# The written-out order of a two-layer kernel re-made: empty places, lags per engine, two combines

## The chip, the cores and the metric

One core of a Trainium2 chip runs the whole program in one launch. The metric is the device time of an execution in microseconds; the kernel before has a median of 3406.33 us over three runs.

## The reference, cut to what matters

The input is (8, 512, 256) in float32: 8 batches of 512 tokens with 256 channels. Four sub-layers follow each other, each closed by a residual and a layer norm:

```
x = layernorm(x + mamba(x))      # 512 inner channels x 16 states, a recurrence over the 512 tokens
x = layernorm(x + moe0(x))       # shared SwiGLU of width 704, and 16 experts of width 176, 4 per token
x = layernorm(x + ssm(x))        # 256 channels x 16 states, a recurrence with constant decay
x = layernorm(x + moe1(x))       # 8 experts of width 512, 2 per token
```

In `mamba` the recurrence is `h = h * exp(delta * A) + delta * B * x` and `y = sum(h * C)` over the 16 states; in `ssm` it is `h = h * sigmoid(A) + x * delta`, summed over the states.

## The kernel before

**Two streams of pieces.** The work is cut into small pieces, and one list, `ORDER`, tells all engines in which order to take them. One stream holds the *mixers*: `("m", b)` is the Mamba layer of batch b, `("s", b)` the second layer's recurrence. A Mamba mixer has 32 scan units `u`, one per two states of a block of 128 channels; an `s` mixer has 16 units `su`. Between the units lie its other pieces: the front of the next mixer (`in`, `xpj`, `dt`, `plus`, or `xp`, `sdl`), the gate `z`, the row loads `rows`, the product `uu`, and the back of the mixer before (`out` or `cy` and `so`, the layer norm `ln`, the turning `tr`, the router `rt`, the dispatch `dsp`, the scatter `sc` of the tokens to their experts' blocks). The *combines* `cb` gather a batch's rows from the experts' output, weigh and add them, and close with a norm.

**A scan unit** goes like this. GpSimd multiplies two states' inputs into the ring `ub` (L782; the ring has 4 slots, and a slot is free when TensorE has summed it); VectorE scans both (L1095, for `s` L1092) and multiplies by C (L1099); GpSimd adds the pair (L790); TensorE adds it into the bank `y_ps` (L1339, for `s` L1347), two units later in the list; VectorE takes a bank of four units (L1108, L1112, L1114).

**The other stream** is the feed-forward work, in 18 *stages*: `("sh", b)` is the shared expert of batch b (12 sub-tiles), `("f0", g)` and `("f1", g)` are the experts of a group of one or two batches (31 or 47, and 30 or 46 sub-tiles). A stage takes its sub-tiles one place after the other in the list `SUBS`, which also has *empty places*, 5 ahead of each stage. The piece `("f", i)` does a software-pipelined step, and each engine has another sub-tile in it: at place i SyncE loads the tokens `xs` of the block at i+5 (L699 waits for its scatter, L705 loads), the gate-up weights of i+3 (L721) and the down weights of i (L735), and stores the output of i-4 (L744, L749); TensorE turns the hidden tile of i-1 (L1468) and the tokens of i+2 (L1476), multiplies gate-up of i+1 (L1492 shared, L1499 experts) and down of i-2 (L1512, L1519); ScalarE takes the tanh of i (L890), copies the turned tiles (L897) and the output of i-3 (L883); VectorE gates i (L1061, L1068), and for a shared stage it adds the output of i-3 (L1078). At an empty place the same step runs with those sub-tiles absent.

**The planner** `merged` deals the two streams into `ORDER` by a cost per piece for VectorE and TensorE (`COST`, `SUB_COST`): a feed-forward piece is next when TensorE's planned time is at least 1.7 us behind VectorE's and the piece isn't `late`. An empty place costs nothing. A place may be dealt only when the stage of the sub-tile five places on has its needs met (`LOOK` is 5): its router for a shared stage, all its scatters for an expert stage. A combine may be dealt when its experts' stage is done.

```
if f_ok and (not m_ok or (t_pe <= t_dve + -1.7 and not late)):
...
place = {p: n + LAG.get((engine, p[0]), 0) for n, p in enumerate(ORDER)}
return sorted(ORDER, key=place.get)
```

**Lags.** Each engine runs `ORDER` in its own version: `LAG` adds to the number of a kind of piece on one engine, and a stable sort follows. Each engine's queue is served in order, so a piece that waits holds all that follow it there. The mixers' order `MIXERS`, the order of the stages and all waits are written from these tables; the instructions of a piece are the same wherever it stands.

Of the kernel before, what the change touches and what calls it, by code (L numbers as in the profile page):

```python
# [13 lines left out]
ACT = mybir.ActivationFunctionType  # L14
# [6 lines left out]
CB = DI // P  # L21
# [5 lines left out]
Q1 = 2  # L27
# [12 lines left out]
def blocks_of(layer, g):  # L40

    rows = len(GROUPS[layer][g]) * L * CHOSEN[layer]
    return (rows + EXPERTS[layer] * (P - 1)) // P
# [12 lines left out]
LOOK, GAP, GAT_RING = 5, 5, 3  # L56
# [18 lines left out]

MIXERS = [('m', 0), ('m', 1), ('m', 2), ('m', 3), ('m', 4), ('s', 0), ('m', 5), ('m', 6), ('s', 1), ('s', 2), ('m', 7), ('s', 3), ('s', 4), ('s', 5), ('s', 6), ('s', 7)]
F_STAGES = [('sh', 0), ('f0', 0), ('sh', 1), ('sh', 2), ('f0', 1), ('sh', 3), ('sh', 4), ('f0', 2), ('f1', 0), ('sh', 5), ('sh', 6), ('f0', 3), ('f1', 1), ('sh', 7), ('f0', 4), ('f1', 2), ('f1', 3), ('f1', 4)]

Sub = namedtuple("Sub", "kind stage n q first last")


def stage_subs(stage):
    kind, g = stage
    if kind == "sh":
        return [Sub(kind, stage, n, t, t == 0, t == SH_TILES - 1) for n in range(2) for t in range(SH_TILES)]
    if kind == "f0":
        return [Sub(kind, stage, n, 0, True, True) for n in range(blocks_of(0, g))]
    return [Sub(kind, stage, n, q, q == 0, q == Q1 - 1) for n in range(blocks_of(1, g)) for q in range(Q1)]


SUBS, STAGE_END, STAGE_START = [], {}, {}
for _stage in F_STAGES:
    SUBS += [None] * GAP
    STAGE_START[_stage] = len(SUBS)
    SUBS += stage_subs(_stage)
    STAGE_END[_stage] = len(SUBS) - 1
SUBS += [None] * GAP
# [38 lines left out]

COMBINES = {('m', 4): [(0, 0)], ('m', 5): [(0, 1)], ('m', 6): [(0, 2)], ('m', 7): [(0, 3), (1, 0)], ('s', 3): [(0, 4)], ('s', 4): [(0, 5)], ('s', 5): [(0, 6), (1, 1)], ('s', 6): [(0, 7), (1, 2)], ('s', 7): [(1, 3), (1, 4)]}


def mixer_pieces():  # L140
    out = front(MIXERS[0])[:-2] + [("rows", MIXERS[0], 0, w, p) for p in range(4) for w in "bc"]
    for i, mixer in enumerate(MIXERS):
# [17 lines left out]
        if i:  # L160
# [4 lines left out]
            put(sent, at, (16 if kind == "m" else 5) if MIXERS[i - 1][0] == "m" else at + 3)  # L165
        put([p for layer, cb in COMBINES.get(mixer, ()) for p in combine(layer, cb)], 2 if kind == "m" else 7, 15 if kind == "m" else 13)
        if i + 1 < len(MIXERS):
            nxt = MIXERS[i + 1]
            ps = front(nxt)
            if kind == "s":  # L170
                put(ps, 0 if nxt[0] == "m" else 12, 13)
            elif nxt[0] == "s":
                put(ps, 17, 30)
            else:
                put(ps[:CB + 2], 20, 28)
                put(ps[CB + 2:-2], 28, 32)
                put(ps[-2:], UM, UM + 1)
            for p in range(4):
                for w in "bc":
                    used = (29 + p + (w == "c")) if kind == "m" else 14 + p  # L180
                    after[min(used, n - 1)].append(("rows", nxt, 0, w, p))
# [6 lines left out]
    for b in range(BATCH):  # L188
# [4 lines left out]

COST = {"u": (3.22, 0.91), "su": (2.6, 1.38), "in": (3.52, 2.2), "xpj": (0.2, 3.6), "dt": (0.0, 0.9), "plus": (1.2, 0),
        "z": (1.4, 1.38), "out": (0.8, 5.25), "tr": (0.1, 1.0), "ctr": (0.1, 1.0), "so": (1.4, 1.8), "xp": (0.1, 1.8),
# [4 lines left out]
def merged():  # L200
# [32 lines left out]
    while i < len(mix) or j < len(SUBS):  # L233
        m_ok = i < len(mix) and needs_of_mix(mix[i]) < j
        need = needs_of_sub(j) if j < len(SUBS) else None
        f_ok = j < len(SUBS) and need < i
        late = f_ok and need >= 0 and done_at[need] + 8.17 > t_dve
        assert m_ok or f_ok, (mix[i] if i < len(mix) else None, j, sub_at(j + LOOK))
# [20 lines left out]

LAG = {("DVE", "cy"): 1, ("DVE", "cb"): 1, ("PE", "u"): 2, ("SP", "f"): 2, ("SP", "cb"): 3}  # L260

# [1336 lines left out]
```

## Time and profile before

| | before |
|---|---|
| median of 3 runs | 3406.33 us (3402.55 to 3406.95) |
| the profiled execution, its own time | 3410.06 us |
| its span, first to last instruction | 3408.3 us |
| mean granted TensorE clock | 0.854 of full speed |
| busy: TensorE, VectorE, GpSimd, ScalarE | 2601.1, 2287.0, 1636.4, 1127.6 us |

Busy times are unions of an engine's instructions; the rest of the span is that engine's idle time. "PE" is TensorE's matmuls and "PEld" its weight loads, DVE is VectorE, ACT ScalarE, POOL GpSimd and SP SyncE. The profile was taken on one execution, 3.73 us above the median of the runs.

### The profile page before, as it was taken

How to read it: one execution, taken by the hardware profiler on the slowest of the kernel's cores; microseconds unless marked ns; L12 is line 12 of the kernel's file. 1: busy time of each engine (PE TensorE's matmuls, PEld its weight loads, DVE VectorE, ACT ScalarE, POOL GpSimd, SP SyncE). 2: the span in 40 equal slices, each digit the busy share in tenths (PEclk: the TensorE clock that was granted, in tenths of full speed). 3: DMA queues.
4: the chain of work that ended last, by engine and by line, in shares of the span. 5: the costliest groups of instructions: out<-in, count | busy, mean ns of one | idle time of the engine just before them, and what ended most of it. 6: DMA issues, size and time to landing. Idle time of an engine off the chain costs nothing. (4 is left out here: it accounts for less than half of the span.)

```text
span 3408.3 us, 32798 instructions
## 1 busy us (share of the span) xinstructions
PE 2601.1 (76%) x8218; PEld 1443.3 (42%) x8218; DVE 2287.0 (67%) x3764; ACT 1127.6 (33%) x2228; POOL 1636.4 (48%) x1063
## 2 busy tenths in 40 slices
PE   4555778654777878878877898778798878888986
PEld 1124345332454534544444345534364433344554
DVE  5987879784788667987974568865636464646333
ACT  3342353421544313435441134432222222312232
POOL 4766456556465356456455445564504352433110
PEclk6667889767989889888998898889889888988898
DMA  5523455224556436756733257746556665657686
GB/s 177 184 81 123 130 170 182 69 77 135 178 178 199 156 112 198 240 175 216 244 131 129 94 183 226 250 165 210 181 188 201 210 200 195 219 203 240 207 293 232
DMA packets 318089, 611.97 MB, mean 180 GB/s; under 512 B 35280, under 2 KB 163408, under 8 KB 317648
## 3 DMA queue, kind: packets, MB, share of 16 engines
q1 hardware_dynamic: 299472, 559.53, 49.9%
q0 software_dynamic: 18432, 50.36, 4.4%
q8 instruction: 70, 1.15, 0.1%
q14 instruction: 115, 0.94, 0.1%
HBM read 509.08 MB, written 100.66 MB: 179 GB/s over the span
## 5 line engine op out<-in xcount | busy, mean ns | idle before, releaser
L782 POOL TENSOR_TENSOR ub<-u_buf,b_rows 128x1024 f32<-128x1024 f32 x256 | 603.9, 2361 | 535.0 <-PE y_ps L1339 519.3
L1499 PE MATMUL gu_ps<-gu_w,tx 128*128 128x352 f32 (+1 forms) x1604 | 730.9, 583 | 17.6 <-DMA gu_w<-gu_in 17.0
L1095 DVE TENSOR_TENSOR_SCAN da<-da,ub 128x512 f32<-128x512 f32 x512 | 625.9, 1222 | 121.4 <-POOL ub L782 72.8
L1519 PE MATMUL o_ps<-dn_w,tx 88*128 88x256 f32 (+1 forms) x1604 | 459.0, 412 | 72.3 <-issue 70.7
L868 ACT ACTIVATE da<-delta,par 128x512 f32<-128x512 f32 x512 | 346.0, 690 | 426.9 <-DVE ub L1099 425.6
L1339 PE MATMUL y_ps<-ub,par 128*128 128x512 f32 x512 | 330.4, 735 | 161.0 <-POOL ub L790 107.7
L1519 PEld LDWEIGHTS o_ps<-dn_w,tx 88*128 88x128 f32 (+1 forms) x1604 | 332.0, 210 | 266.3 <-issue 208.8
L790 POOL TENSOR_TENSOR ub<-ub 128x512 f32<-128x512 f32 x256 | 328.3, 1283 | 178.8 <-DVE ub L1099 178.4
L897 ACT COPY tx<-gu_ps 128x512 f32<-128x512 f32 (+1 forms) x426 | 218.4, 513 | 568.9 <-PE gu_ps L1476 380.1
L1061 DVE SCALAR_TENSOR_TENSOR tanh_f<-tanh_f,gu_ps 128x256 f32<-128x256 f32 (+1 forms) x497 | 187.6, 377 | 305.1 <-ACT tanh_f L890 303.6
L1499 PEld LDWEIGHTS gu_ps<-gu_w,tx 128*128 128x128 f32 x1604 | 305.6, 212 | 182.7 <-issue 126.1
L1099 DVE TENSOR_TENSOR ub<-da,c_rows 128x512 f32<-128x512 f32 x512 | 353.9, 691 | 17.6
L1092 DVE TENSOR_TENSOR_SCAN ub<-da,ub 128x512 f32<-128x512 f32 x256 | 296.3, 1204 | 99.0 <-POOL ub L782 93.8
L1468 PE MATMUL gu_ps<-par,h 128*88 128x128 f32 (+1 forms) x802 | 172.1, 299 | 236.7 <-DVE h L1068 236.3
L824 POOL DMA_INDIRECT xs_dram<-xg,slots x192 | 187.4, 976 | 305.1 <-DVE slots L1231 217.3
L840 POOL DMA_INDIRECT gat<-ys_dram,slots x192 | 185.4, 966 | 230.6 <-DMA ys_dram<-yo 126.9
L1347 PE MATMUL y_ps<-ub,par 128*16 128x512 f32 x512 | 255.7, 635 | 47.8 <-DVE ub L1092 47.8
L890 ACT ACTIVATE tanh_f<-gu_ps 128x256 f32<-128x256 f32 (+1 forms) x497 | 176.9, 357 | 321.0 <-PE gu_ps L1492 193.7
L1468 PEld LDWEIGHTS gu_ps<-par,h 128*88 128x88 f32 (+1 forms) x802 | 95.0, 141 | 426.3 <-issue 406.8
L1492 PE MATMUL gu_ps<-xgT,gu_w 128*128 128x256 f32 x768 | 200.7, 412 | 39.5 <-DMA gu_w<-sgu_in 31.6
L1339 PEld LDWEIGHTS y_ps<-ub,par 128*128 128x128 f32 x512 | 108.7, 227 | 256.7 <-POOL ub L790 127.7
L883 ACT COPY yo<-o_ps 128x256 f32<-128x256 f32 x302 | 111.5, 369 | 317.6 <-PE o_ps L1519 310.8
(145 smaller groups left out, 3009.4 us busy)
## 6 DMA issues: line engine op xcount, KB each, us to landing
dn_w<-dn_in SPq DMA_DIRECT2D x401, 256.0 KB, 4.3
gu_w<-gu_in SPq DMA_DIRECT2D x198, 512.0 KB, 4.6
gu_w<-gu_in SPq DMA_DIRECT2D x203, 352.0 KB, 3.9
xs<-xs_dram SPq DMA_DIRECT2D x302, 128.0 KB, 3.9
ys_dram<-yo SPq DMA_DIRECT2D x302, 128.0 KB, 3.9
b_rows<-bc_dram SPq DMA_DIRECT2D x64, 512.0 KB, 6.4
c_rows<-bc_dram SPq DMA_DIRECT2D x64, 512.0 KB, 6.4
gu_w<-sgu_in SPq DMA_DIRECT2D x48, 512.0 KB, 4.9
```

Of the source, the lines that this page charges most:

```text
L782: nc.gpsimd.tensor_tensor(ub[:, v % UNIT_RING], src.to_broadcast([P, 2, L]), rows[what][:, slot], ALU.mult).then_inc(bx_done, 1)
L790: nc.gpsimd.tensor_tensor(x[:, 0], x[:, 0], x[:, 1], ALU.add).then_inc(paired, 1)
L868: nc.scalar.activation(da[j][:], delta[:, c], ACT.Exp, scale=neg_a[:, c, s:s + 1]).then_inc(da_done, 1)
L897: nc.scalar.copy(tx[:, i % TX_RING].rearrange("p a k n -> p (a k n)")[:, lo:hi], bank[:, lo:hi]).then_inc(t_drained, 1)
L1092: nc.vector.tensor_tensor_scan(x, da[j][:, s:s + 1].to_broadcast([P, L]), x, 0.0, ALU.mult, ALU.add).then_inc(bank_free, 1)
L1095: link(nc.vector.tensor_tensor_scan(da[j][:], da[j][:], x, 0.0, ALU.mult, ALU.add))
L1099: nc.vector.tensor_tensor(x, da[j][:], rows["c"][:, slot, j], ALU.mult).then_inc(bank_free, 1)
L1339: nc.tensor.matmul(y_ps[:], ident, ub[:, v % UNIT_RING, 0], start=(k % 4 == 0), stop=(k % 4 == 3)).then_inc(reduced, 1)
L1347: nc.tensor.matmul(y_ps[0:NST, :], onecol[:, NST - 1 - st:2 * NST - 1 - st], ub[:, v % UNIT_RING, j], start=(k == 0 and j == 0), stop=(k = ...
L1468: last = nc.tensor.transpose(bank[0:n, j * P:(j + 1) * P], h[:, no % H_RING, j * n:(j + 1) * n], ident)
L1499: last = nc.tensor.matmul(bank[:, 0:n], tx[:, (first - 2) % TX_RING, 1, k], w[:, k * n:(k + 1) * n], start=(k == 0), stop=(k == KD - 1))
L1519: last = nc.tensor.matmul(o_ps[:, 0:D], tx[0:rows_n, (i - 1) % TX_RING, 0, j], w[0:rows_n, j * D:(j + 1) * D], start=(s.first and j == 0), ...
```

## The change

Only the tables that shape the list are changed; no piece's instructions are. The number of empty places ahead of each of the 18 stages becomes a number of its own: 0 ahead of sh 3, f1 0, sh 5, sh 7, f0 4 and f1 2, 9 ahead of sh 2, 3 ahead of f0 1, and 5 as before elsewhere. `stage_subs` can cut a stage into parts (all its limits are None, so none is cut). The combine of layer 1's batch 0 moves from mixer `m 7` to `s 2`, and that of batch 2 from `s 6` to `s 7`. The planner's constants and the windows of some pieces within a mixer change slightly, and `LAG` gets other and more entries.

```diff
--- before.py
+++ after.py
@@ -73,27 +73,34 @@
 
 
 
-MIXERS = [('m', 0), ('m', 1), ('m', 2), ('m', 3), ('m', 4), ('s', 0), ('m', 5), ('m', 6), ('s', 1), ('s', 2), ('m', 7), ('s', 3), ('s', 4), ('s', 5), ('s', 6), ('s', 7)]
-F_STAGES = [('sh', 0), ('f0', 0), ('sh', 1), ('sh', 2), ('f0', 1), ('sh', 3), ('sh', 4), ('f0', 2), ('f1', 0), ('sh', 5), ('sh', 6), ('f0', 3), ('f1', 1), ('sh', 7), ('f0', 4), ('f1', 2), ('f1', 3), ('f1', 4)]
+MIXERS = [("m", 0), ("m", 1), ("m", 2), ("m", 3), ("m", 4), ("s", 0), ("m", 5), ("m", 6), ("s", 1), ("s", 2), ("m", 7), ("s", 3), ("s", 4), ("s", 5), ("s", 6), ("s", 7)]
+
+F_STAGES = [
+    ("sh", 0, None, None, 5), ("f0", 0, None, None, 5), ("sh", 1, None, None, 5),
+    ("sh", 2, None, None, 9), ("f0", 1, None, None, 3), ("sh", 3, None, None, 0),
+    ("sh", 4, None, None, 5), ("f0", 2, None, None, 5), ("f1", 0, None, None, 0),
+    ("sh", 5, None, None, 0), ("sh", 6, None, None, 5), ("f0", 3, None, None, 5),
+    ("f1", 1, None, None, 5), ("sh", 7, None, None, 0), ("f0", 4, None, None, 0),
+    ("f1", 2, None, None, 0), ("f1", 3, None, None, 5), ("f1", 4, None, None, 5),
+]
 
 Sub = namedtuple("Sub", "kind stage n q first last")
 
 
-def stage_subs(stage):
-    kind, g = stage
+def stage_subs(kind, g, lo, hi):
+    stage = (kind, g)
     if kind == "sh":
         return [Sub(kind, stage, n, t, t == 0, t == SH_TILES - 1) for n in range(2) for t in range(SH_TILES)]
     if kind == "f0":
-        return [Sub(kind, stage, n, 0, True, True) for n in range(blocks_of(0, g))]
-    return [Sub(kind, stage, n, q, q == 0, q == Q1 - 1) for n in range(blocks_of(1, g)) for q in range(Q1)]
-
-
-SUBS, STAGE_END, STAGE_START = [], {}, {}
-for _stage in F_STAGES:
-    SUBS += [None] * GAP
-    STAGE_START[_stage] = len(SUBS)
-    SUBS += stage_subs(_stage)
-    STAGE_END[_stage] = len(SUBS) - 1
+        return [Sub(kind, stage, n, 0, True, True) for n in range(blocks_of(0, g))[lo:hi]]
+    return [Sub(kind, stage, n, q, q == 0, q == Q1 - 1) for n in range(blocks_of(1, g))[lo:hi] for q in range(Q1)]
+
+
+SUBS, STAGE_END = [], {}
+for _kind, _g, _lo, _hi, _gap in F_STAGES:
+    SUBS += [None] * _gap
+    SUBS += stage_subs(_kind, _g, _lo, _hi)
+    STAGE_END[_kind, _g] = len(SUBS) - 1
 SUBS += [None] * GAP
 SUB_NO, _n = {}, 0
 for _i, _s in enumerate(SUBS):
@@ -134,7 +141,7 @@
 
 
 
-COMBINES = {('m', 4): [(0, 0)], ('m', 5): [(0, 1)], ('m', 6): [(0, 2)], ('m', 7): [(0, 3), (1, 0)], ('s', 3): [(0, 4)], ('s', 4): [(0, 5)], ('s', 5): [(0, 6), (1, 1)], ('s', 6): [(0, 7), (1, 2)], ('s', 7): [(1, 3), (1, 4)]}
+COMBINES = {("m", 4): [(0, 0)], ("m", 5): [(0, 1)], ("m", 6): [(0, 2)], ("m", 7): [(0, 3)], ("s", 3): [(0, 4)], ("s", 4): [(0, 5)], ("s", 5): [(0, 6), (1, 1)], ("s", 6): [(0, 7)], ("s", 2): [(1, 0)], ("s", 7): [(1, 2), (1, 3), (1, 4)]}
 
 
 def mixer_pieces():
@@ -163,17 +170,17 @@
             at = 15 if kind == "m" else 2
             put([p for p in ps if p[0] != "sc"], 0, at)
             put(sent, at, (16 if kind == "m" else 5) if MIXERS[i - 1][0] == "m" else at + 3)
-        put([p for layer, cb in COMBINES.get(mixer, ()) for p in combine(layer, cb)], 2 if kind == "m" else 7, 15 if kind == "m" else 13)
+        put([p for layer, cb in COMBINES.get(mixer, ()) for p in combine(layer, cb)], 2 if kind == "m" else 3, 16 if kind == "m" else 13)
         if i + 1 < len(MIXERS):
             nxt = MIXERS[i + 1]
             ps = front(nxt)
             if kind == "s":
                 put(ps, 0 if nxt[0] == "m" else 12, 13)
             elif nxt[0] == "s":
-                put(ps, 17, 30)
+                put(ps, 18, 29)
             else:
                 put(ps[:CB + 2], 20, 28)
-                put(ps[CB + 2:-2], 28, 32)
+                put(ps[CB + 2:-2], 28, 33)
                 put(ps[-2:], UM, UM + 1)
             for p in range(4):
                 for w in "bc":
@@ -191,7 +198,7 @@
     return out
 
 
-COST = {"u": (3.22, 0.91), "su": (2.6, 1.38), "in": (3.52, 2.2), "xpj": (0.2, 3.6), "dt": (0.0, 0.9), "plus": (1.2, 0),
+COST = {"u": (3.22, 0.91), "su": (2.6, 1.38), "in": (3.56, 2.2), "xpj": (0.2, 3.6), "dt": (0.0, 0.9), "plus": (1.2, 0),
         "z": (1.4, 1.38), "out": (0.8, 5.25), "tr": (0.1, 1.0), "ctr": (0.1, 1.0), "so": (1.4, 1.8), "xp": (0.1, 1.8),
         "sdl": (1.0, 2.0), "cy": (0.8, 1.0), "ln": (2.21, 0), "rt": (2.56, 0.8), "dsp": (2.5, 0.3), "cb": (1.59, 0)}
 SUB_COST = {"sh": (1.0, 3.27), "f0": (0.55, 3.0), "f1": (1.01, 3.35), None: (0.0, 0.0)}
@@ -234,7 +241,7 @@
         m_ok = i < len(mix) and needs_of_mix(mix[i]) < j
         need = needs_of_sub(j) if j < len(SUBS) else None
         f_ok = j < len(SUBS) and need < i
-        late = f_ok and need >= 0 and done_at[need] + 8.17 > t_dve
+        late = f_ok and need >= 0 and done_at[need] + 7.25 > t_dve
         assert m_ok or f_ok, (mix[i] if i < len(mix) else None, j, sub_at(j + LOOK))
         if f_ok and (not m_ok or (t_pe <= t_dve + -1.7 and not late)):
             s = SUBS[j]
@@ -257,7 +264,7 @@
 ORDER = merged()
 
 
-LAG = {("DVE", "cy"): 1, ("DVE", "cb"): 1, ("PE", "u"): 2, ("SP", "f"): 2, ("SP", "cb"): 3}
+LAG = {("DVE", "in"): 1, ("DVE", "cy"): 1, ("DVE", "cb"): 1, ("ACT", "rt"): 3, ("POOL", "uu"): 1, ("PE", "u"): 3, ("PE", "out"): 2, ("SP", "f"): 2, ("SP", "hid"): 2, ("SP", "cb"): 3, ("PE", "cb"): 1, ("DVE", "xp"): 1, ("SP", "u"): 3}
 
 
 def order_of(engine):
```

## Rows read from the trace of the kernel before

**Rows 1.** The page: span, busy time of the engines, 40 slices.

```profile
span 3408.3 us, 32798 instructions
...
PE 2601.1 (76%) x8218; PEld 1443.3 (42%) x8218; DVE 2287.0 (67%) x3764; ACT 1127.6 (33%) x2228; POOL 1636.4 (48%) x1063
...
PE   4555778654777878878877898778798878888986
...
DVE  5987879784788667987974568865636464646333
```

**Rows 2.** Busy time by stretch: start:end length, busy (instructions), clock, DMA.

```profile
0.00:289.70 289.70, 144.97 (x248) 53.61 (x248) 235.13 (x293) 104.81 (x149) 178.04 (x107) 0.66 0.39 135
289.70:2464.20 2174.50, 1657.29 (x5366) 958.34 (x5367) 1603.25 (x2526) 772.98 (x1506) 1173.83 (x751) 0.87 0.52 169
2464.20:3380.20 916.00, 795.35 (x2591) 429.18 (x2590) 441.19 (x927) 245.35 (x566) 276.94 (x199) 0.89 0.66 222
```

**Rows 3.** What TensorE waited for: total us, times, longest.

```profile
PE gu_ps L1468 <- DVE h L1068: 236.3, 120, 8.4
PE y_ps L1339 <- POOL ub L790: 107.7, 29, 27.1
...
PE gu_ps L1492 <- DMA gu_w<-sgu_in: 31.6, 7, 11.9
```

**Rows 4.** Stage boundaries, last to first gating: f0 1/sh 3, f0 4/f1 2, all six.

```profile
1138.40:1146.70 8.30, 7.84 (x26) 5.83 (x27) 4.43 (x7) 2.75 (x8) 6.71 (x4) 0.71 0.42 119
...
2773.60:2784.30 10.70, 7.00 (x22) 3.66 (x21) 2.07 (x7) 2.45 (x7) 0.00 (x0) 0.88 0.86 280
sum 78.80, PE 58.23 PEld 39.32 DVE 32.16 ACT 23.41 POOL 32.23; mean PE 9.71 PEld 6.55 DVE 5.36 ACT 3.90 POOL 5.37
```

**Rows 5.** TensorE around the boundary of f0 4 and f1 2.

```profile
2776.45 1.10 PE L1519 MATMUL o_ps<-dn_w,tx 88*128 88x256 f32 x4 [0.69 <-issue]
...
2780.57 2.77 PE L1499 MATMUL gu_ps<-gu_w,tx 128*128 128x512 f32 x4 [2.80 <-DMA gu_w<-gu_in]
```

**Rows 6.** The kernel's chain of work, an expert sub-tile near its end.

```profile
3262.22 1.72 PE gu_ps L1499 x4
```

**Rows 7.** VectorE at the same boundary.

```profile
2773.57 0.34 DVE L1068 TENSOR_TENSOR h<-tanh_f,gu_ps 128x176 f32<-128x176 f32 x1
...
2784.26 0.42 DVE L1068 TENSOR_TENSOR h<-tanh_f,gu_ps 128x256 f32<-128x256 f32 x1
```

**Rows 8.** TensorE's waits from 289.7 us to 3380.2 us.

```profile
PE y_ps L1339 <- POOL ub L790: 63.3, 14, 27.1
```

**Rows 9.** All waits: GpSimd for TensorE, VectorE for GpSimd.

```profile
POOL ub L782 <- PE y_ps L1339: 522.1, 127, 17.3
...
DVE da L1095 <- POOL ub L782: 72.8, 9, 33.7
```

**Rows 10.** Matmuls of line 1328: count, shortest, median and longest ns.

```profile
L1328 PE MATMUL mix<-x_in,par x244: 590/592/1223, 7.0 to 2314.0; 128*128 128x512 f32 x122
```

**Rows 11.** Groups of instructions in m 7, 2044.9 to 2311.8 us.

```profile
L840 POOL DMA_INDIRECT gat<-ys_dram,slots x24 | 23.0, 959 | 14.4 <-DVE r L1240 8.4 <-issue 5.7
...
L1240 DVE SCALAR_TENSOR_TENSOR r<-gat,wts,r 128x256 f32<-128x256 f32 x24 | 18.5, 775 | 0.6
```

**Rows 12.** Line 1240 over the whole run: shortest, median, longest ns.

```profile
L1240 DVE SCALAR_TENSOR_TENSOR r<-gat,wts,r x192: 477/485/7506, 967.1 to 3399.3; 128x256 f32<-128x256 f32 x192
```

**Rows 13.** Waits of SyncE's queue: whole run; then 600 to 850; 2220 to 2240.

```profile
SPq L699 <- DMA xs_dram<-xg,slots: 73.8, 4, 31.3
...
SPq L699 <- DMA xs_dram<-xg,slots: 31.3, 1, 31.3
...
SPq L699 <- DMA xs_dram<-xg,slots: 24.1, 1, 24.1
```

**Rows 14.** Busy time by mixer: s 2, m 7.

```profile
1922.00:2038.50 116.50, 103.66 (x303) 49.81 (x301) 71.56 (x118) 34.32 (x62) 40.01 (x18) 0.87 0.47 158
2044.90:2311.80 266.90, 206.97 (x698) 124.31 (x697) 206.32 (x333) 110.75 (x230) 148.76 (x103) 0.87 0.67 216
```

## The prediction, made before the changed kernel was run

> **What bounds the kernel now.** The page comes first [rows 1]. No engine fills the span: TensorE's matmuls are busy for 2601.1 of 3408.3 us (76%), VectorE for 2287.0 (67%). The two lines of slices say more than the shares. VectorE is at 7 to 9 tenths in the first half and at 3 to 6 in the last third, TensorE at 5 in the first slices and at 7 to 9 from then on. So the limit changes, and the reader should look at stretches [rows 2]. Until 289.7 us there is no feed-forward work: TensorE idles for 289.7 - 145.0 = 144.7 us and VectorE is the bound (235.1 busy). From there to 2464.2 us both streams run, and neither engine is full: TensorE idles for 2174.5 - 1657.3 = 517.2 us, VectorE for 571.3. From 2464.2 to 3380.2 us VectorE is half idle (441.2 of 916.0) and TensorE is at 87%, with 120.7 us idle. The kernel ends with TensorE's feed-forward work. All of that work has to be done, so a microsecond that TensorE no longer idles after 289.7 us is nearly a microsecond of the time. That is my yardstick: 517.2 + 120.7 = 638 us are what an order could give back, and the question is how much this one does.
>
> The waits say what those 638 us are made of [rows 3]. The largest group is the turning of a hidden tile that waits for VectorE's gating: 236.3 us in 120 waits, none over 8.4 us. The sums of scan units that wait for GpSimd's pair come to 107.7 us in 29 waits, and seven of the shared stages' gate-up products wait for their weights, 31.6 us in all. They are many short waits and no single long one.
>
> **The change, part by part.**
>
> *Empty places.* Before, each stage has 5; now six boundaries have none. 90 places ahead of stages become 5+5+5+9+3+0+5+5+0+0+5+5+5+0+0+0+5+5 = 62. An empty place costs the planner nothing, so a run of five is dealt at once, with no mixer piece in it. On the engines the pipeline of sub-tiles runs dry and fills again: TensorE does the last turning and the last two downs, has no gate-up to put between them, and then meets gate-up weights that SyncE asked for only two places earlier in a list that passed at once. The last boundary shows it [rows 5]: after the downs TensorE stands for 2.80 us until the weights land. VectorE sees the same as 2784.26 - 2773.57 = 10.7 us between two gatings [rows 7]. Over the six boundaries that now close, 78.8 us pass and TensorE is idle for 78.8 - 58.2 = 20.6 us of them [rows 4]. Not all comes back. The stretch from 289.7 to 2464.2 us has 24% idle anyway and the last one 13%, so of 78.8 us some 8 to 19 us might be idle without any gap; I let 12 of the 20.6 us come back. There is a second part. After such a pause matmuls are slow for a while: the four of the first gate-up take 2.77 us [rows 5], where the same four take 1.72 in a steady stretch [rows 6]. One us for each of the six boundaries is 6 us. So the gaps give 12 + 6 = 18 us. The lower bound is nothing (the idle moves to the next wait), and the upper is all the idle and two slow groups at each boundary, 20.6 + 12 = 33 us.
>
> Here the trace and a rule can be laid side by side. The granted clock is 0.71 in the first and 0.88 in the last of the six boundaries [rows 4], a mean of the levels 1.2 and 2.4 GHz, and matmuls of one shape take 592 ns in the median and up to 1223 [rows 10]. The Trainium skill (TensorE: Matmul & The Clock Gate, "What's actually happening") has the slow level as the default and says that activity releases it. The trace agrees as far as these rows go. By the rule each closed pause spares slow matmuls on top of its own length, and the sum has the 6 us (12 at most); if the slow matmuls came from something else, the gaps would give 12 us and the sum would be 6 us smaller.
>
> The zero gaps have a price to exclude. SyncE waits for the scatter at the place five ahead of an expert stage (L699). With no empty places this wait stands ahead of the loads for the last sub-tiles of the stage before. It costs only where the scatter is late. It waits four times in the whole run, 73.8 us together; one of 31.3 us is ahead of f0 1 and one of 24.1 us ahead of f1 1 [rows 13]. f1 1 keeps its 5 places. f0 1 goes from 5 to 3, so two sub-tiles of sh 2 come behind that wait, with one down load. I put it at 0 to 5 us and take 1: TensorE stands there until the scatter is over in any case, 27.1 us at once in the longest of its waits for GpSimd [rows 3]. The 9 places ahead of sh 2 let sh 1 drain earlier, in m 3, where nobody needs it: 0.
>
> *Lags.* The sort is stable. A piece with lag 1 ties with its neighbour and stays ahead of it, so lag 1 changes nothing. ("DVE","in"), ("POOL","uu"), ("PE","cb") and ("DVE","xp") are therefore no edits at all. Lag 2 lets a piece fall behind one neighbour, lag 3 behind two. The one that counts is ("PE","u") from 2 to 3, for 280 pieces. I counted in the order before: in 88 of 280 the item two behind has work for TensorE and isn't itself a `u` (21 z, 15 feed-forward steps, 14 in, 9 dt, 8 tr and 21 others). There the sum is now done one such item later. Such an item is two to four matmuls of 0.592 us [rows 10], some 1.8 us. What it gives: TensorE's waits for the pair after 289.7 us are 63.3 us in 14 waits [rows 8], and 27.1 of it is the scatter's. At most 14 x 88/280 x 1.8 = 8 us are covered. What it takes: a slot of `ub` comes free later. GpSimd waits for TensorE's sums 127 times, yet the Mamba scans wait for GpSimd only 9 times, 72.8 us [rows 9]; 9 x 88/280 x 1.8 = 5 us. Net -3 us, with bounds -8 and, if all 127 waits reached VectorE, 127 x 88/280 x 1.8 = +72 us. I take the value near the counted waits, since 118 of the 127 are hidden today.
>
> The others are small. ("PE","out") moves 16 pieces behind one neighbour, ("ACT","rt") takes 16 router exponentials out of the way of the next two items, ("SP","hid") moves 16 loads by one, ("SP","u") moves only the zero fills of the first mixer, all of it in queues with slack; together -2, between -8 and +8.
>
> *Combines.* (1, 0) leaves m 7, where it is 8 of 24 gathers of 959 ns and 8 of 24 weighted sums of 775 ns [rows 11], 8 x 0.775 = 6.2 us of VectorE. In s 2 it meets a stretch where VectorE is 61% busy (71.6 of 116.5) against 77% in m 7 (206.3 of 266.9) [rows 14]. The sums' median over the run is 485 ns with a longest of 7506 [rows 12], so about (775 - 485) x 8 = 2.3 us of the 6.2 are stalls that a quieter stretch may spare. I take -2, bounds -8 and +4. (1, 2) goes from s 6 to s 7, where VectorE is half idle: 0.
>
> *The planner's constants* (8.17 to 7.25, 3.52 to 3.56, windows shifted by a unit) let a stage start about a microsecond sooner and redeal single places: 0 as a term, and the source of the first rival.
>
> **The sum** is -18 + 1 - 3 - 2 - 2 = -24 us. The profiled execution took 3410.1 us, which makes 3386 there; that run was 3.7 us above the median, so the median after should be near 3382.
>
> **The rivals.** *A: the redealing is worth more than the gaps.* The 236.3 us in 120 short waits for gating [rows 3] hang on what lies between a gate-up and its turning, which every shift in the order changes. If the middle stretch fell from 24% idle to 21%, that is 0.03 x 2174.5 = 65 us less, 3341; some of it would be the gaps' own idle, so 3325 to 3359. For it: the wait is the largest of all. Against: nothing in the diff aims at it.
>
> *B: slower, by the ring.* Lag 3 holds `ub` slots. The price is 88 x 1.8 = 158 us of later releases, half of them (127 of 256 units) at a time when GpSimd is waiting, so 79 us. Today 9 of 127 such waits reach a scan. The gain of 24 us is gone when about a third of the 79 us reach VectorE and from it TensorE, and at one half the time is 3382 + 3 + 40 = 3425. For it: GpSimd's 522.1 us of waiting for exactly this sum [rows 9]. Against: in the last 916 us there are no Mamba units.
>
> *C: nothing to see.* TensorE's idle at a boundary moves to the next wait for weights or for gating, and the lags cancel: 3400 to 3413.
>
> **How the numbers follow.** The forecast (3360 to 3399) has 0.45, A 0.18, C 0.14, B and other losses of its kind 0.23. Forecast and A are faster by more than 0.2% (6.8 us, about what a measurement of this kernel can tell from no change), 0.63 together. The likeliest time is 3382. The range must reach into A and B: 3335 to 3420 leaves out some 0.1 below, where A is strong, and 0.1 above, where half or more of the held slots are felt.
>
> **What the profile after would show.** Right: between the last gating of the stage before and the first of sh 3, f1 0, sh 5, sh 7, f0 4 and f1 2 some 5 us each instead of 8 to 22; TensorE's idle after 289.7 us near 610 instead of 638; its waits for the pair a few us shorter, and GpSimd's waits for the sum longer, with the scans' waits for GpSimd still near 73 us; m 7 shorter by some us and s 2 not longer by as much. Wrong: scans that wait for GpSimd for over 100 us (B); waits for gating well under 236 us (A); boundaries that are short and an idle sum that stays near 638 (C); or a late scatter ahead of f0 1 or f1 2 that now holds loads of the stage before.

## The result, and the profile after

The changed kernel takes 3313.98 us in the median of four runs (3308.11 to 3319.32), against 3404.44 us for four runs of the kernel before (3391.82 to 3406.95). The ratio is 0.9757 with a 95% interval of 0.9734 to 0.9780: 2.4% faster. That is 90 us between the medians and 83 us by the ratio, where 3382 us had been forecast. The time lies below the range of 3335 to 3420. Run again (e18), beside eleven runs of the kernel before, it gave 0.9774 (0.9743 to 0.9804), 77 us.

The page of the kernel after, in the lines that answer to [rows 1], shows the same 8218 matmuls.

```profile
span 3310.7 us, 32790 instructions
...
PE 2551.5 (77%) x8218; PEld 1418.8 (43%) x8218; DVE 2292.3 (69%) x3764; ACT 1125.2 (34%) x2224; POOL 1639.8 (50%) x1063
...
PE   3566788654877787788886898687898879788986
...
DVE  6987888895898668887985377875537465556333
```

The span is 97.6 us shorter than that of the profile before. TensorE's busy time fell from 2601.1 to 2551.5 us, so its idle time fell from 807.2 to 759.2. Between these two profiles half of the difference is thus idle that went, and the other half is the same matmuls done in less time. The mean granted clock rose from 0.854 to 0.865. The second half holds some luck of the execution: the profile of e18, the same kernel after, has the same idle (758.8 us), but 2565.0 us of matmuls at a clock of 0.861.

By stretch (start:end length, then busy time and count of PE, PEld, DVE, ACT, POOL, then clock, DMA share, GB/s), cut at the same work as in [rows 2]:

```profile
0.00:277.98 277.98, 142.21 (x248) 54.37 (x248) 231.13 (x294) 104.85 (x149) 178.68 (x107) 0.68 0.41 140
277.98:2380.20 2102.22, 1621.80 (x5366) 942.13 (x5367) 1608.37 (x2525) 771.51 (x1504) 1176.35 (x751) 0.88 0.53 174
2380.20:3282.30 902.10, 784.03 (x2592) 420.10 (x2591) 445.36 (x927) 244.35 (x564) 277.18 (x199) 0.90 0.67 225
```

The head is 11.7 us shorter, the middle 72.3, the last stretch 13.9. TensorE's idle fell by 9.0 us in the head and from 637.9 to 480.4 + 118.1 = 598.5 us behind it. So most of the gain is in the middle, 36.8 us of it idle, where the scans of the Mamba mixers and the experts share the engines.

TensorE's waits (total us, times, longest), to be laid beside [rows 3]; line numbers are 7 higher than before, so L1475 answers to L1468, L1346 to L1339 and L1499 to L1492:

```profile
PE gu_ps L1475 <- DVE h L1075: 251.5, 117, 11.9
PE y_ps L1346 <- POOL ub L797: 105.7, 27, 27.9
...
PE gu_ps L1499 <- DMA gu_w<-sgu_in: 10.9, 2, 5.7
...
PE mix L1335 <- DMA x_in<-xT_in: 6.3, 1, 6.3
```

The waits for gating, on which rival A rested, got longer (236.3 to 251.5 us), and the waits for GpSimd's pair are as they were (107.7 to 105.7). The shared stages' waits for weights fell from 31.6 to 10.9 us.

The boundaries that lost their empty places, last to first gating, as in [rows 4] (sh 3, f1 0, f1 2 and the sum of the six):

```profile
1084.10:1088.50 4.40, 3.96 (x18) 3.17 (x19) 4.30 (x7) 2.28 (x6) 2.82 (x3) 1.00 0.84 230
1513.50:1530.90 17.40, 13.06 (x45) 8.33 (x43) 14.68 (x24) 4.96 (x10) 13.33 (x11) 0.90 0.53 174
...
2677.90:2684.70 6.80, 6.12 (x23) 2.82 (x22) 2.99 (x5) 2.11 (x5) 5.25 (x5) 1.00 0.80 239
sum 53.30, PE 42.78 PEld 27.87 DVE 32.58 ACT 21.04 POOL 25.65; mean PE 7.13 PEld 4.64 DVE 5.43 ACT 3.51 POOL 4.27
```

They take 53.3 us in place of 78.8, and the clock in the last of them is 1.00 where it was 0.88. The 25.5 us are not all saved: TensorE's idle in them fell from 20.6 to 10.5 us, and 26 of their 199 matmuls are now done outside of them. With s 2 and m 7, beside [rows 14]:

```profile
1847.70:1984.40 136.70, 121.56 (x383) 63.76 (x382) 83.80 (x152) 45.00 (x87) 46.12 (x25) 0.86 0.57 183
1992.90:2227.40 234.50, 179.30 (x615) 105.15 (x614) 192.92 (x299) 99.36 (x205) 141.38 (x95) 0.89 0.65 212
```

m 7 is 32.4 us shorter and s 2 20.2 us longer.

### The profile page after: what moved, and what is told of

It is laid out like the page before. It is cut to its first block, busy times and chain, and to the rows that moved or that the text cites. A ratio compares the mean times of both kernels' runs of the same rounds, so it can differ in the third digit from the quotient of the medians.

```text
span 3310.7 us, 32790 instructions
## 1 busy us (share of the span) xinstructions
PE 2551.5 (77%) x8218; PEld 1418.8 (43%) x8218; DVE 2292.3 (69%) x3764; ACT 1125.2 (34%) x2224; POOL 1639.8 (50%) x1063
## 4 chain that ended last, share of the span: by engine, by line
PE 35%; DVE 19%; issue 12%; POOL 8%; DMA 3%; ACT 2%; SPq 0%; DVEq 0%; POOLq 0%; ACTq 0%
PE gu_ps L1506 10%; DVE da L1102 6%; PE o_ps L1526 5%; PE y_ps L1354 4%; POOL xs_dram L831 4%; PE mix L1335 3%; PE gu_ps L1499 3%; POOL ub L789 2%; DVE r L1247 2%; DVE ub L1106 2%; PE gu_ps L1475 2%; PE y_ps L1346 2%; POOL gat L847 2%; DVE tanh_f L1068 1%; PE o_ps L1519 1%
## 5 line engine op out<-in xcount | busy, mean ns | idle before, releaser
L1506 PE MATMUL gu_ps<-gu_w,tx 128*128 128x352 f32 (+1 forms) x1604 | 719.2, 575 | 16.8 <-DMA gu_w<-gu_in 16.7
L1526 PE MATMUL o_ps<-dn_w,tx 88*128 88x256 f32 (+1 forms) x1604 | 444.2, 402 | 58.5 <-issue 56.7
L1346 PE MATMUL y_ps<-ub,par 128*128 128x512 f32 x512 | 316.8, 707 | 149.8 <-POOL ub L797 105.7
L1526 PEld LDWEIGHTS o_ps<-dn_w,tx 88*128 88x128 f32 (+1 forms) x1604 | 324.1, 204 | 245.8 <-issue 188.6
L1106 DVE TENSOR_TENSOR ub<-da,c_rows 128x512 f32<-128x512 f32 x512 | 353.7, 691 | 17.6
L1475 PE MATMUL gu_ps<-par,h 128*88 128x128 f32 (+1 forms) x802 | 168.8, 294 | 251.9 <-DVE h L1075 251.5
L1354 PE MATMUL y_ps<-ub,par 128*16 128x512 f32 x512 | 258.1, 638 | 38.7 <-DVE ub L1099 38.7
L1475 PEld LDWEIGHTS gu_ps<-par,h 128*88 128x88 f32 (+1 forms) x802 | 93.2, 139 | 449.6 <-issue 432.6
L1247 DVE SCALAR_TENSOR_TENSOR r<-gat,wts,r 128x256 f32<-128x256 f32 x192 | 164.2, 856 | 107.8 <-DMA gat<-ys_dram,slots 91.6
L1499 PE MATMUL gu_ps<-xgT,gu_w 128*128 128x256 f32 x768 | 202.3, 413 | 22.1 <-issue 11.1
L1346 PEld LDWEIGHTS y_ps<-ub,par 128*128 128x128 f32 x512 | 102.8, 219 | 260.3 <-POOL ub L797 117.6
```

The costliest lines, as they stand in the source:

```text
L1106: nc.vector.tensor_tensor(x, da[j][:], rows["c"][:, slot, j], ALU.mult).then_inc(bank_free, 1)
L1346: nc.tensor.matmul(y_ps[:], ident, ub[:, v % UNIT_RING, 0], start=(k % 4 == 0), stop=(k % 4 == 3)).then_inc(reduced, 1)
L1354: nc.tensor.matmul(y_ps[0:NST, :], onecol[:, NST - 1 - st:2 * NST - 1 - st], ub[:, v % UNIT_RING, j], start=(k == 0 and j == 0), stop=(k = ...
L1475: last = nc.tensor.transpose(bank[0:n, j * P:(j + 1) * P], h[:, no % H_RING, j * n:(j + 1) * n], ident)
L1499: last = nc.tensor.matmul(bank[:, which * D:(which + 1) * D], w[:, lo:lo + P], xgT[:, k, s.n * D:(s.n + 1) * D], start=(k == 0), stop=(k = ...
L1506: last = nc.tensor.matmul(bank[:, 0:n], tx[:, (first - 2) % TX_RING, 1, k], w[:, k * n:(k + 1) * n], start=(k == 0), stop=(k == KD - 1))
```

## The experiments

"Before" in a ratio is the kernel before on the same chip. Its medians were 3395 us with e1 to e4, 3398 with e5 to e8, 3398 with e9 to e12, 3397 with e13 to e16 and 3392 with e17 and e18; its single runs spread from 3375 to 3416. That is why small parts need their interval. The microseconds given for a part are its ratio times that median, and can differ from the difference of the medians by some 4 us.

### The four parts by themselves: e1 to e4

**e1**, the kernel before with all new lags:

```diff
-LAG = {("DVE", "cy"): 1, ("DVE", "cb"): 1, ("PE", "u"): 2, ("SP", "f"): 2, ("SP", "cb"): 3}
+LAG = {..., ("ACT", "rt"): 3, ("PE", "u"): 3, ("PE", "out"): 2, ("SP", "hid"): 2, ("SP", "u"): 3, ...}
```

> The kernel before with the new lags alone. What was predicted gives about -5 us (-3 for TensorE's sums, -2 for the rest), so 3400. The theory that the sums' lag was mis-sized expects most of the 90 us here, -50 to -70, and TensorE's wait for the pair well under 107.7 us. The theory that the empty places carry the gain expects no more than -10.

Measured: 3363.09 us, ratio 0.9908 (0.9874 to 0.9942), -31 us. TensorE waits for the pair for 107.7 us, not a microsecond less than before. There is a gain, though less than the -50 to -70 of the theory that the sums' lag was mis-sized, and the shorter wait that was to be its sign isn't there.

**e2**, the kernel before with the new empty places (0 at six boundaries, 9 ahead of sh 2, 3 ahead of f0 1):

```diff
-    SUBS += [None] * GAP
+    SUBS += [None] * _gap
```

> The kernel before with the new numbers of empty places alone. The prediction's term is -17 us (bounds 0 and -33). The theory that the empty places carry the gain expects -50 or more, with matmuls less often slow (TensorE's busy time down by some 30 us); the lag theory expects -10 to -25.

Measured: 3352.41 us, ratio 0.9884 (0.9859 to 0.9908), -39 us: more than the prediction's bound of -33, less than the theory that they carry all.

**e3**, the kernel before with the combines' part:

```diff
-... 2 if kind == "m" else 7, 15 if kind == "m" else 13)
+... 2 if kind == "m" else 3, 16 if kind == "m" else 13)
-("m", 7): [(0, 3), (1, 0)] ... ("s", 6): [(0, 7), (1, 2)], ("s", 7): [(1, 3), (1, 4)]
+("m", 7): [(0, 3)] ... ("s", 2): [(1, 0)], ("s", 6): [(0, 7)], ("s", 7): [(1, 2), (1, 3), (1, 4)]
```

> The kernel before with the combines' part alone: two combines moved, and the windows of all combines within a mixer widened (from unit 2 to 16 and 3 to 13 in place of 2 to 15 and 7 to 13). The prediction's term is -2 us. A theory that the density of combines holds up VectorE, and through its gating TensorE, expects -15 to -30, most of it in m 7 and the s mixers from s 3 on.

Measured: 3397.62 us, ratio 1.0013 (0.9994 to 1.0031): no difference. What m 7 loses (266.9 to 240.6 us), s 2 gets (116.5 to 139.6).

**e4**, the kernel before with the planner's constants and the windows of the fronts:

```diff
-... done_at[need] + 8.17 > t_dve        "in": (3.52, 2.2)    put(ps, 17, 30)    put(ps[CB + 2:-2], 28, 32)
+... done_at[need] + 7.25 > t_dve        "in": (3.56, 2.2)    put(ps, 18, 29)    put(ps[CB + 2:-2], 28, 33)
```

> The kernel before with the planner's constants (8.17 to 7.25, 3.52 to 3.56) and the windows of the fronts alone. The prediction has 0 as a term. If the redealing of single places is what helps, -20 or more with a shorter wait for gating; else within 7 us of before.

Measured: 3381.41 us, ratio 0.9965 (0.9949 to 0.9982), -12 us, between the two expectations. TensorE's wait for gating is 230.8 us against 236.3, so shorter waits for gating make at most half of it. Where the rest comes from was not taken further.

The four parts make -31 - 39 + 4 - 12 = -78 us, where the whole gave -83 and, in e18, -77. Within their intervals they add up.

### Which empty places: e5, e6, e16

**e5**, only the six zeros:

```diff
-    ("sh", 3), ("f1", 0), ("sh", 5), ("sh", 7), ("f0", 4), ("f1", 2)  with 5 empty places each
+    the same with 0
```

> The kernel before with no empty places at the six boundaries alone (sh 2 and f0 1 keep 5). If closed boundaries carry the empty places' gain, -25 to -35 with TensorE's busy time 20 us or more lower; if the 9 places ahead of sh 2 carry it, -10 or less.

Measured: 3371.01 us, ratio 0.9919 (0.9893 to 0.9945), -27 us (-36 to -19). The six boundaries in its profile, as a sum beside the one of [rows 4]:

```profile
sum 49.10, PE 36.86 PEld 25.57 DVE 30.87 ACT 20.02 POOL 19.41; mean PE 6.14 PEld 4.26 DVE 5.14 ACT 3.34 POOL 3.24
```

Their idle fell from 20.6 to 12.2 us only, while TensorE's idle over the whole span fell by 23.5 (807.2 to 783.7). The sign that the closed boundaries were to show, 20 us less of busy time, isn't there: 2598.2 us against 2601.1. So the gain is in this profile idle, and most of it lies outside of the six windows; what carries it there isn't shown.

**e6**, only the 9 and the 3:

```diff
-    ("sh", 2) with 5, ("f0", 1) with 5
+    ("sh", 2) with 9, ("f0", 1) with 3
```

> The kernel before with 9 empty places ahead of sh 2 and 3 ahead of f0 1 alone. The prediction had 0 for the 9 and +1 for the 3. The theory that SyncE's queue stood behind the store of sh 1's output (81.9 us in one wait) and held weights and inputs of the next pieces expects -8 to -20, with that wait and TensorE's 11.9 us for the first weights of sh 2 gone.

Measured: 3385.24 us, ratio 0.9960 (0.9937 to 0.9983), -14 us. **e16**, the 9 without the 3:

```diff
-    ("sh", 2) with 5
+    ("sh", 2) with 9
```

> The kernel before with 9 empty places ahead of sh 2 alone (f0 1 keeps 5). The theory that SyncE's queue comes free of the store of sh 1 expects nearly all of the -14 us of e6, -8 to -14; if the 3 places ahead of f0 1 are the gain, under -5.

Measured: 3394.37 us, ratio 0.9990 (0.9963 to 1.0017), -3 us. SyncE's waits between 600 and 850 us show that the 9 places do what I thought. Before:

```profile
SPq L744 <- DVE yo L1078: 126.9, 4, 81.9
```

and in e16, where L751 answers to L744:

```profile
SPq L728 <- PE gu_ps L1499: 83.2, 2, 75.5
SPq L751 <- DVE yo L1085: 44.7, 3, 23.4
```

The wait of 81.9 us for the store is down to 23.4 at most, and a wait of 75.5 us for a slot of the weights' ring stands in its place. TensorE's wait for the shared stages' weights did get shorter (31.6 to 17.6 us), and still nothing is clearly faster. So my theory for e6 fell. Whether the 3 places ahead of f0 1 are worth the rest stays open: the intervals of e6 and e16 overlap.

### Which lags: e7, e8, e12, e13

**e7**, only the lag of TensorE's sums:

```diff
-("PE", "u"): 2
+("PE", "u"): 3
```

> The kernel before with the lag of TensorE's sums alone from 2 to 3. The prediction's term is -3 (bounds -8 and +72). If the sums' lag is what the lags gave, -20; if it is SyncE's lags, within 7 us of before.

Measured: 3359.55 us, ratio 0.9884 (0.9850 to 0.9917), -39 us. One digit gives as much as all the empty places of e2. The prediction had it at -3, with no bound below -8. **e13** takes it out of the kernel after:

```diff
-("PE", "u"): 3
+("PE", "u"): 2
```

> The kernel after with the lag of TensorE's sums back at 2. If the parts add up, it loses what the lag gave alone: 3345 to 3355, +30 to +40 over the kernel after. If the lag only mends what the old numbers of empty places had spoiled, under +15.

Measured: 3342.58 us, ratio 0.9850 (0.9809 to 0.9891), 29 us over the kernel after by the medians, and 26 to 32 by the ratios of e18 and of the first measurement. It is worth nearly as much inside the whole.

**e8**, only SyncE's lags:

```diff
+("SP", "hid"): 2, ("SP", "u"): 3
```

> The kernel before with SyncE's two new lags alone (the hidden states' load behind one more piece, the zero fills of the first mixer behind two). The prediction counted them with -2 for all small lags. The theory that a load of x for the second mixer stood behind the wait of a zero fill expects -8 to -12, all of it before 280 us, and TensorE's wait for x (22.7 us) about 9 us shorter.

Measured: 3387.57 us, ratio 0.9977 (0.9952 to 1.0002): -8 us, an interval that just holds no change. The profile has what was expected. These are TensorE's first products of the second mixer, before and in e8 (start, duration, count, idle ahead):

```profile
136.98 3.75 PE L1328 MATMUL mix<-x_in,par 128*128 128x512 f32 x4 [8.85 <-DMA x_in<-xT_in]
```

```profile
130.23 1.98 PE L1335 MATMUL mix<-x_in,par 128*128 128x512 f32 x4 [1.36 <-DVE z_g L1283]
```

The load of x no longer stands behind the wait of a zero fill in SyncE's queue, and the second mixer's scans begin 8 us sooner.

**e12**, only the lags of the router piece and of `out`:

```diff
+("ACT", "rt"): 3, ("PE", "out"): 2
```

> The kernel before with the lags of ScalarE's router piece (3) and of TensorE's out (2) alone. The lags together gave -31 us, the sums' alone -39 and SyncE's -8, so this would have to cost some +10 to +16 if the parts add up; the prediction had it within -2. If they don't add up it is within 7 us of before.

Measured: 3400.99 us, ratio 1.0001 (0.9981 to 1.0021): nothing. The parts e7, e8 and e12 add up to -47 where e1 has -31; the intervals are wide (e7 alone -51 to -28, e1 -43 to -20), so that the lags hinder each other isn't shown.

### Why the sums' lag works: e9, e10, e11, e14

What e7 changed in the waits (total us, times, longest). Before:

```profile
PE y_ps L1339 <- POOL ub L790: 107.7, 29, 27.1
ACT z_g L948 <- PE mix L1328: 98.9, 28, 15.6
...
ACT xgT L968 <- PE mix L1354: 72.9, 30, 7.1
...
ACT front_t L932 <- PE mix L1382: 59.7, 23, 9.5
...
DVE da L1095 <- ACT da L868: 47.9, 33, 4.4
...
DVE z_g L1276 <- ACT z_g L948: 31.0, 11, 7.5
```

In e7, with the lines 7 higher:

```profile
PE gu_ps L1475 <- DVE h L1075: 236.6, 124, 8.5
PE y_ps L1346 <- POOL ub L797: 110.2, 28, 27.5
...
ACT z_g L955 <- PE mix L1335: 76.1, 27, 13.6
...
ACT xgT L975 <- PE mix L1361: 63.0, 30, 6.3
...
ACT front_t L939 <- PE mix L1389: 44.6, 22, 8.7
...
DVE da L1102 <- ACT da L875: 33.6, 30, 4.2
...
DVE z_g L1283 <- ACT z_g L955: 17.9, 8, 5.5
```

TensorE's wait for the pair did not get shorter. But ScalarE waits 22.8 us less for the projection z and 15.1 less for dt, 9.9 less for the turned tiles of `tr` (xgT), and VectorE waits 14.3 us less for the decays and 13.1 less for the gate. By the program's order the chain would go so: a sum stands ahead of the projection z in TensorE's queue and waits for GpSimd's pair; ScalarE stands with its tanh of z in its own queue until the projection is there; behind it stand the decays of the next scan units; VectorE's scan waits for them, and its gating, for which TensorE waits, stands behind the scan. The last link doesn't show as a wait: TensorE's waits for gating are 236.6 us, as before (236.3). What shows is the pace. From 289.7 us to the last gating of f0 3, 4810 matmuls in both, before and in e7 (columns as in [rows 2]):

```profile
289.70:2209.80 1920.10, 1461.01 (x4810) 863.13 (x4810) 1442.66 (x2272) 699.28 (x1357) 1035.92 (x660) 0.87 0.51 167
289.70:2159.50 1869.80, 1423.79 (x4810) 842.48 (x4810) 1441.69 (x2271) 699.18 (x1357) 1035.56 (x660) 0.88 0.53 172
```

The stretch is 50.3 us shorter, and behind it e7 gains nothing more. VectorE's busy time is the same, so its idle fell by 49.3 us; TensorE's idle fell by 13.1 and its busy time by 37.2. That fits a stretch whose pace VectorE's chain sets.

**e9** and **e10** split the 280 `u` pieces by that chain. e9 gives lag 3 only to the 30 that have z or dt two pieces behind, e10 to all others:

```diff
     place = {p: n + LAG.get((engine, p[0]), 0) for n, p in enumerate(ORDER)}
+    if engine == "PE":
+        for n, p in enumerate(ORDER[:-2]):
+            if p[0] == "u" and ORDER[n + 2][0] in ("z", "dt"):       # e10: not in
+                place[p] = n + 3
```

> The kernel before with lag 3 only for those 30 of the 280 sums whose piece two behind is a z or a dt; all others keep 2. New theory (the chain through ScalarE): z and dt are projections that ScalarE waits for in its queue ahead of the decays of the next units; a sum ahead of them on TensorE waits for GpSimd's pair and holds them, and so VectorE's scans. It expects at least half of the -39 us here, -18 to -35. A theory that the sums' own place matters (the pair is ready later) expects a third of it at most, -13.

> The kernel before with lag 3 for all sums but those 30. The chain through ScalarE expects the smaller part, -5 to -18 (in and tr are left in it); the theory of the sums' own place expects -25 to -35.

Measured: e9 3366.88 us, ratio 0.9928 (0.9901 to 0.9954), -25 us by the ratio; e10 3375.10 us, ratio 0.9935 (0.9910 to 0.9960), -22 us. 30 of the 88 pieces that I had counted bring about half of it. e10 gives more than the -5 to -18 that the chain expected. The waits are clearer than the times. In e9 (lines 11 higher than before):

```profile
ACT z_g L959 <- PE mix L1339: 76.9, 26, 13.2
ACT xgT L979 <- PE mix L1365: 73.3, 30, 6.8
...
ACT front_t L943 <- PE mix L1393: 41.9, 21, 9.4
...
DVE da L1106 <- ACT da L879: 39.7, 32, 3.6
...
DVE z_g L1287 <- ACT z_g L959: 16.6, 10, 5.1
```

In e10:

```profile
ACT z_g L959 <- PE mix L1339: 98.5, 29, 14.4
...
ACT xgT L979 <- PE mix L1365: 62.6, 30, 6.5
ACT front_t L943 <- PE mix L1393: 59.3, 23, 8.8
...
DVE da L1106 <- ACT da L879: 38.7, 30, 2.9
...
DVE z_g L1287 <- ACT z_g L959: 27.0, 11, 6.3
```

Only e9 takes the wait for z from 98.9 to 76.9 us, that for dt from 59.7 to 41.9, and the gate's from 31.0 to 16.6; e10 leaves all three nearly as they were. So it is shown that a sum ahead of z or dt holds ScalarE, and by z the gate. The link from there to the decays isn't shown: VectorE's wait for them fell alike in both (47.9 to 39.7 and 38.7), and it is 39.2 us in e3 too, which isn't faster. The 22 us of e10 have a mark of their own, the wait of ScalarE for `tr`: 72.9 us before, 62.6 in e10, 63.0 in e7, and 73.3 in e9. `in` and the feed-forward steps are also among what e10 lets ahead, and no run tells which of them gives the time.

**e11** goes a step further:

```diff
-("PE", "u"): 2
+("PE", "u"): 4
```

> The kernel before with lag 4 for TensorE's sums. The chain theory expects a further gain of some 5 to 15 us over lag 3 (-45 to -55 in all) as more projections pass a sum; the rival of the prediction (the ring's slots held too long) expects the gain to turn, -20 or less, with the Mamba scans waiting for GpSimd for over 100 us in place of 72.8.

Measured: 3406.90 us, ratio 1.0015 (0.9992 to 1.0039). The whole gain is gone, some 45 us against e7. This is the mechanism of rival B, one step later than I had put it:

```profile
POOL ub L789 <- PE y_ps L1346: 610.8, 126, 21.2
...
DVE da L1102 <- POOL ub L789: 92.3, 21, 33.6
...
DVE y_ps L1119 <- PE y_ps L1346: 38.3, 11, 7.6
```

GpSimd waits 610.8 us for TensorE's sums (530.1 in e7, 522.1 before), the scans wait for GpSimd 21 times in place of 9, and VectorE waits 38.3 us for a finished bank (13.2 in e7). The scans' waits, 92.3 us, stay under the 100 us that I had named as B's mark; with the banks they are 44.8 us more than in e7, as much as was lost. **e14** lets only z and dt ahead of a sum by one more piece, in the kernel after:

```diff
+    if engine == "PE": ... if p[0] == "u" and ORDER[n + 3][0] in ("z", "dt"): place[p] = n + 4
```

> The kernel after, in which a sum also lets a z or dt three pieces behind go first (lag 4 for those sums only, 3 for the rest). The chain through ScalarE expects a further -3 to -10 us, as the sums that gain nothing keep their place; the ring's theory expects a loss of 3 or more, as lag 4 for all cost 47 us against lag 3.

Measured: 3323.61 us, ratio 0.9792 (0.9751 to 0.9833), 10 us over the kernel after by the medians, but the intervals overlap, so neither theory is shown. That lag 3 is the best whole step rests on e11.

### Empty places that are left: e15, e17, e18

**e15**, the kernel after with none ahead of f1 3 and f1 4:

```diff
-    ("f1", 3, None, None, 5), ("f1", 4, None, None, 5),
+    ("f1", 3, None, None, 0), ("f1", 4, None, None, 0),
```

> The kernel after with no empty places ahead of f1 3 and f1 4 either. In the profile of the kernel after these two boundaries take 13.3 and 12.8 us, with 4.9 and 4.3 us of TensorE's idle. The term of the prediction (about 3 us for each boundary, idle and slow matmuls) expects -6; if SyncE's wait for the scatter now holds the loads of the stage before, 0 or slower.

Measured: 3302.41 us, ratio 0.9742 (0.9701 to 0.9783), the lowest median of all, 12 us under the kernel after by the medians but only 5 by the ratios. The two boundaries (length, then the busy times) were in the kernel after

```profile
2975.00:2988.30 13.30, 8.44 (x26) 4.41 (x25) 0.83 (x2) 2.41 (x7) 1.90 (x2) 0.87 0.73 246
3172.50:3185.30 12.80, 8.54 (x25) 4.58 (x24) 0.83 (x2) 2.52 (x7) 1.94 (x2) 0.73 0.84 256
```

and are now

```profile
2972.30:2976.20 3.90, 3.90 (x16) 2.32 (x15) 0.83 (x2) 1.47 (x4) 0.00 (x0) 1.00 0.72 253
3162.50:3166.50 4.00, 4.00 (x17) 2.41 (x16) 0.89 (x3) 1.51 (x4) 0.00 (x0) 1.00 0.92 290
```

They are 18.2 us shorter together, with TensorE never idle in them, where the kernel after had 4.9 and 4.3 us of its idle. Some of the work in a boundary only moves out of the window (51 matmuls are in them before and 33 after), so the two are worth less than that, and the times don't tell 5 us from 12. The clock in the boundaries went from 0.87 and 0.73 to 1.00.

**e17** closes f1 1 too, where SyncE waits for a late scatter, besides f1 3 and f1 4 as in e15; **e18** is the kernel after again, on the same chip.

```diff
-    ("f1", 1, None, None, 5), ... ("f1", 3, None, None, 5), ("f1", 4, None, None, 5),
+    ("f1", 1, None, None, 0), ... ("f1", 3, None, None, 0), ("f1", 4, None, None, 0),
```

> The kernel after with no empty places ahead of f1 1, f1 3 and f1 4. If a late scatter behind SyncE's wait holds the last loads of f0 3, it costs 5 to 20 us against e15 (3302), 3307 to 3322, with TensorE waiting for weights near 2120 us; if that wait only stands where TensorE stood anyway, 3295 to 3303.

> The kernel after itself, unchanged, as the measure for e17 on one chip: 3314, within 7 us.

Measured: e17 3313.53 us, ratio 0.9763 (0.9732 to 0.9795); e18 3316.92 us, ratio 0.9774 (0.9743 to 0.9804). e17 is 11 us over e15 by the medians, but neither the difference between e17 and e15 nor that between e15 and the kernel after is clear of their intervals. The mark of a late scatter, TensorE waiting for weights near 2120 us, isn't in e17's profile: from 2100 to 2150 us TensorE waits for GpSimd's pair (17.7 us) and for VectorE, and for no weights. So a cost of the late scatter isn't shown.

## Why the prediction was wrong

*What bounds the kernel.* The kernel ends with TensorE's work, as I said, but up to 2210 us TensorE's idle isn't the measure of the time: in e7 that stretch got 50.3 us shorter with 13.1 us less of idle. I also read the slices too smoothly. TensorE is at 6, 5 and 4 tenths from some 600 to 850 us, not at 7 to 9. The yardstick was too short as well: I counted the 638 us of idle as what an order could give back, and of the 97.6 us between the profiles 48.0 are idle and 49.6 busy time, at a mean granted clock of 0.865 in place of 0.854. Part of the second is luck of the execution. The slow level had a term at six boundaries only (6 us), and none for the hundreds of short waits.

*Empty places at the six boundaries.* Predicted -18 with bounds 0 and -33, measured -27 (e5), and -39 with the 9 and the 3 (e2). Size low, and the mechanism only in part as I had it: the boundaries got shorter, but e5's six windows lost 8.3 us of idle where I had 12, and the idle of the whole span 23.5. The 6 us for slow matmuls can't be told in e5's busy time (2.9 us less). The granted clock of the last boundary did rise from 0.88 to 1.00 with the pause gone. By the Trainium skill (TensorE: Matmul & The Clock Gate, "What's actually happening") the slow level is the default and activity releases it; this trace agrees.

*The late scatter.* Predicted 0 to 5 us for f0 1. The 9 and the 3 together gave -14 (e6) and the 9 alone nothing that can be told (e16), so no cost shows, but a gain that I didn't have.

*Lag 1 is no edit.* This holds: the instructions of every engine come out in the same order with these entries and without. On TensorE `cb` does change place with a lagged `u`, but `cb` has no instruction there.

*The sums' lag.* This step failed, and it is the main reason for the miss: "What it gives: TensorE's waits for the pair after 289.7 us are 63.3 us in 14 waits" and so at most 8 us. It gave 39 (e7), or 26 to 32 inside the whole (e13). I had priced the reordering by the wait of the instruction that is put back, and the gain was with the instructions that are let ahead: z and dt came sooner to ScalarE (22.8 and 15.1 us less of waiting), and 30 such pieces alone gave 25 us (e9). TensorE's own wait for the pair stayed at 107.1 to 110.5 us in e1, e7, e9 and e10. The other half (e10) is shown as a time and not as a cause. The price on the other side was judged rightly at lag 3 (the scans' waits for GpSimd are 72.6 us in e7, as before), and lag 4 shows that rival B was real (e11).

*The other lags.* Predicted -2: SyncE's -8 with an interval that touches zero (e8), the rest 0 (e12). I had called the zero fills a queue with slack. In the profile before SyncE issues the load of x right behind a zero fill, and TensorE's wait of 8.85 us for that load was missed.

*Combines.* Predicted -2, measured no difference (e3).

*The constants.* Predicted 0, measured -12 (e4). Rival A was this term, with waits for gating as its mark. The time came out where A had put it and beyond (3314 against 3325 to 3359), but not by A's mechanism: those waits grew to 251.5 us. That rival A's time came near is luck.

*The sum.* The forecast had -24, the whole gave -77 to -90. By the single runs the sums' lag is 36 us of what was missing, the empty places are 22 and the constants 12.

*The signs.* TensorE's idle after 289.7 us is 598.5, near the 610 of the forecast. The boundaries were to take some 5 us each and take 4.0 to 17.4; f1 0, the longest, is 17.4 where it was 22.3. GpSimd's waits for the sum were to get longer: they did in e7 (522.1 to 530.1), and in the whole they are shorter (494.7). m 7 is shorter and s 2 longer by less, as said.

## What to carry to other kernels

When instructions change places on one engine, don't look at the wait of the one that goes back but at who waits for the ones that go ahead, and at what stands behind the waiter in its own queue: here ScalarE's 98.9 us of waiting for z and 59.7 for dt were the rows to price. Move by one step and measure, since the ring that pays for it is hit all at once (-39 us at one step, +5 at two). And don't take the idle inside a pause as the bound of what closing it can give: e5 lost 8.3 us of idle in its six windows and 27 us in time. Where the rest came from isn't shown.

## What the runs showed of the hardware

**The clock moves the time of one and the same kernel.** In the 100 runs of the kernel before beside the experiments the mean granted clock lies between 0.848 and 0.861 and the time between 3375 and 3416 us; the two go together (correlation -0.83), and 0.010 of clock goes with some 25 us. Which is cause of which the runs don't tell. Two profiles of the kernel after differ in the same way: spans of 3310.7 and 3323.8 us at a clock of 0.865 and 0.861, with TensorE idle for 759.2 and 758.8 us and busy for 2551.5 and 2565.0.

**Shorter matmuls.** The same 8218 matmuls took 2601.1 us in one order and 2551.5 in the other. In the page's groups of instructions the experts' gate-up products have a mean of 583 ns before and 575 after, the sums of scan units 735 and 707. The lines after (busy us, then mean ns):

```profile
L1506 PE MATMUL gu_ps<-gu_w,tx 128*128 128x352 f32 (+1 forms) x1604 | 719.2, 575 | 16.8 <-DMA gu_w<-gu_in 16.7
...
L1346 PE MATMUL y_ps<-ub,par 128*128 128x512 f32 x512 | 316.8, 707 | 149.8 <-POOL ub L797 105.7
```

That a good part of a scheduling gain comes back as shorter matmuls, and not as less idle, is what I had not expected in this size. How much is open. One profile of each kernel says half. The kernel gained 77 to 90 us in its times, and if 48 of them are idle, 29 to 42 are left for shorter matmuls: an estimate, a bit over a third to a bit under half. Single profiles mislead here: e3, no faster than the kernel before, has 2580.6 us of busy time, and e5, 27 us faster, has 2598.2.
